# First transfers and the first pair of a transformer block: tables loaded a phase earlier, projections in four banks, GpSimd in the prologue

## The diff under test

Cosine and sine tables and the first raw weights of self-attention are loaded in the first phase into tiles that both phases use (before, the first phase loaded a short piece of the tables, and self-attention the rest). The four projections of pair 0 go to the four banks of `scores`, which is not yet in use. In body(-1) GpSimd makes the low halves of pair 0 and the last sum of the rotation of pair 1. In cross-attention only pair 0's keys and values are loaded ahead of the first swap; the second weight and pairs 1 and 2 follow swaps, and the next phase's weights are loaded at step 2. In feed-forward TensorE starts with the first weight's halves and waits for the second's ahead of its first use.

```diff
@@ -222,7 +222,7 @@
 
-def phase_start(nc, io, keep, sem, k_dram, v_dram):
+def phase_start(nc, io, keep, sem, k_dram, v_dram, ahead):
 
@@ -268,16 +268,15 @@
         w_lo = sb("cx_w_lo", [P, 2, KD * 2 * HALF], F32R)
-        cos = sb("cx_cos", [P, M], F32)
-        sin = sb("cx_sin", [P, M], F32)
+        cos, sin = ahead.tile["cos"], ahead.tile["sin"]
         z = sb("cx_k_rows", [P, HP, B, M], F32)
...
         v_ps = [ps(f"cx_v_ps{u}", [P, hr, P], F32) for u in range(2)]
-        c_in, c_cs, c_stat, c_mom, c_var, c_rs, c_norm, c_turn, c_mod, c_low = (
-            sem(f"cx_{n}") for n in ("in", "cs", "stat", "mom", "var", "rstd", "xn", "turned", "mod", "ylo"))
+        c_in, c_stat, c_mom, c_var, c_rs, c_norm, c_turn, c_mod, c_low = (
+            sem(f"cx_{n}") for n in ("in", "stat", "mom", "var", "rstd", "xn", "turned", "mod", "ylo"))
         s_w = [sem(f"cx_w{n}") for n in range(2)]
@@ -316,8 +315,7 @@
                 sp.dma_start(w_raw[:, 1], io["w_ctx"][1].rearrange("p k z r m -> p (k z r m)")).then_inc(s_w[1], 16)
-                for dst, src in ((cos[:], io["cos"][:, 0:M]), (sin[:], io["sin"][:, 0:M])):
-                    sp.dma_start(dst, src).then_inc(c_cs, 16)
+                ahead.load(sp)
 
@@ -357,7 +355,7 @@
                     rows_n = z_swap[:, half(n)].rearrange("p h b m -> p (h b) m")
-                    nc.gpsimd.tensor_tensor(rows_n, rows_n, sin[:].unsqueeze(1).to_broadcast([P, hr * B, M]),
+                    nc.gpsimd.tensor_tensor(rows_n, rows_n, sin[:, 0:M].unsqueeze(1).to_broadcast([P, hr * B, M]),
                                             ALU.mult).then_inc(s_sin, 1)
@@ -367,7 +365,7 @@
                     normalised(g)
-                pool.wait_ge(c_cs, 32)
+                pool.wait_ge(ahead.loaded, ahead.total)
                 sine(0)
@@ -547,11 +545,11 @@
                 def cosines(n):
-                    dve.wait_ge(c_cs, 32)
+                    dve.wait_ge(ahead.loaded, ahead.total)
                     dve.wait_ge(s_evac, 2 * (n + 1))
...
                     rows_n = z[:, half(n)].rearrange("p h b m -> p (h b) m")
-                    nc.vector.tensor_tensor(rows_n, rows_n, cos[:].unsqueeze(1).to_broadcast([P, hr * B, M]), ALU.mult) \
+                    nc.vector.tensor_tensor(rows_n, rows_n, cos[:, 0:M].unsqueeze(1).to_broadcast([P, hr * B, M]), ALU.mult) \
                       .then_inc(s_cos, 1)
@@ -589,20 +587,17 @@
 
-def phase_self_attention(nc, io, keep, sem, o_dram, wqk_split, wv_split):
+def phase_self_attention(nc, io, keep, sem, o_dram, wqk_split, wv_split, ahead):
 
...
 
-        wqk_raw = sb("wqk_raw", [P, KD, 2, P], F32)
+        wqk_raw, wv_raw, cos, sin = (ahead.tile[n] for n in ("wqk_raw", "wv_raw", "cos", "sin"))
         wqk_hi = sb("wqk_hi", [P, KD, 2, P], F32R)
         wqk_lo = sb("wqk_lo", [P, KD, 2, P], F32R)
-        wv_raw = sb("wv_raw", [P, KD, 2 * P], F32)
         wv_hi = sb("wv_hi", [P, KD, 2 * P], F32R)
         wv_lo = sb("wv_lo", [P, KD, 2 * P], F32R)
-        cos = sb("cos", [P, N], F32)
-        sin = sb("sin", [P, N], F32)
         z = [sb("q_rows", [P, N], F32), sb("k_rows", [P, N], F32)]
@@ -629,9 +624,8 @@
         n_const = 4
-        s_table = sem("sa_table")
         s_wqk, s_wv = (Counter(sem(f"sa_{n}"), 2, 16) for n in ("wqk", "wv"))
-        s_qkraw, s_vraw = (Counter(sem(f"sa_{n}"), 1, 16) for n in ("qkraw", "vraw"))
+        s_qkraw, s_vraw = (Counter(sem(f"sa_{n}"), 1, 16, start=-16) for n in ("qkraw", "vraw"))
         s_qkhi, s_qklo, s_vhi, s_vlo = (Counter(sem(f"sa_{n}"), 1) for n in ("qkhi", "qklo", "vhi", "vlo"))
@@ -673,11 +667,15 @@
                 kind, i, ahead = jobs[n]
-                if real(t + ahead):
+                if real(t + ahead) and (kind != "proj" or t + ahead):
                     break
...
         first_scans = 2 * KT - 2
+
+        def proj_bank(p, i):
+
+            return scores[:, i // 2, i % 2] if p == 0 else work[:]
 
@@ -783,10 +781,6 @@
 
-                qk_raw(0)
-                v_raw(0)
-                sp.dma_start(cos[:], io["cos"]).then_inc(s_table, 16)
-                sp.dma_start(sin[:], io["sin"]).then_inc(s_table, 16)
                 qk_store(0)
@@ -808,7 +802,7 @@
                     for m, (w, x, k) in enumerate(steps):
-                        mm = nc.tensor.matmul(work[:], w[:, k, zz], x[:, k, first:first + HALF], start=(m == 0),
+                        mm = nc.tensor.matmul(proj_bank(p, i), w[:, k, zz], x[:, k, first:first + HALF], start=(m == 0),
                                               stop=(m == len(steps) - 1))
@@ -832,6 +826,9 @@
                     if not real(p):
+                        return
+                    if kind == "proj" and p == 0:
+                        projection(i, p)
                         return
@@ -928,7 +925,7 @@
                         act.wait_ge(s_swap[i // 2].sem, s_swap[i // 2].at(p - 1, 2))
-                    nc.scalar.activation(z[i // 2][:, half(i % 2)], work[:], ACT.Copy).then_inc(s_zread.sem, 1)
+                    nc.scalar.activation(z[i // 2][:, half(i % 2)], proj_bank(p, i), ACT.Copy).then_inc(s_zread.sem, 1)
 
@@ -957,15 +954,15 @@
                 def high_qk(p):
-                    after(act, s_qkraw, p, 1)
                     if p:
+                        after(act, s_qkraw, p, 1)
                         after(act, s_proj, p - 1, 4)
...
                 def high_v(g):
-                    after(act, s_vraw, g, 1)
                     if g:
+                        after(act, s_vraw, g, 1)
                         after(act, s_vproj, 2 * g - 1, 2)
@@ -1030,7 +1027,7 @@
                     after(dve, s_zread, p, i + 1)
-                    nc.vector.tensor_tensor(z_cos[i // 2][:, half(i % 2)], work[:], cos[:, half(i % 2)], ALU.mult) \
+                    nc.vector.tensor_tensor(z_cos[i // 2][:, half(i % 2)], proj_bank(p, i), cos[:, half(i % 2)], ALU.mult) \
                       .then_inc(s_cos.sem, 1)
@@ -1063,17 +1060,17 @@
                         top(t, s, 0)
-                        if s == 1 and real(t + 1):
+                        if s == 1 and real(t + 1) and t >= 0:
                             low(0, t + 1, 1 - u)
-                        if s == 3 and real(t + 1):
+                        if s == 3 and real(t + 1) and t >= 0:
                             low(1, t + 1, 1 - u)
-                        if s == 5 and real(t + 2):
+                        if s == 5 and real(t + 2) and t != -1:
                             rope_add(0, t + 2)
...
                             low_qk(t + 3)
-                        if s == 7 and real(t + 2):
+                        if s == 7 and real(t + 2) and t != -1:
                             rope_add(1, t + 2)
@@ -1103,17 +1100,25 @@
                 low_v(0)
-                dve.wait_ge(s_table, 32)
                 after(dve, s_mask, 0, 0)
...
             def _(pool):
-                pool.wait_ge(s_table, 32)
 
...
                     nc.gpsimd.tensor_tensor(z_rot[n][:], z_rot[n][:], sin[:], ALU.mult).then_inc(s_sin.sem, 1)
+
+                def first_low(n):
+                    after(pool, s_hi, 0, n + 1)
+                    nc.gpsimd.tensor_tensor((q_lo, k_lo)[n][0][:], z_rot[n][:], as_f32((q_hi, k_hi)[n][0][:]), ALU.subtract) \
+                      .then_inc(s_lo.sem, 1)
+
+                def second_rope(n):
+                    after(pool, s_cos, 1, 2 * n + 2)
+                    after(pool, s_sin, 1, n + 1)
+                    nc.gpsimd.tensor_tensor(z_rot[n][:], z_rot[n][:], z_cos[n][:], ALU.add).then_inc(s_rope.sem, 1)
 
@@ -1130,10 +1135,14 @@
                     for s in range(STEPS):
+                        if t == -1 and s in (1, 3):
+                            first_low(s // 2)
                         if s == 4 and real(t + 2):
...
                             sine(1, t + 2)
+                        if t == -1 and s in (5, 7):
+                            second_rope(s // 2 - 2)
                         if real(t):
@@ -1400,17 +1409,20 @@
                     sp.dma_start(dst, src).then_inc(s_in, 16)
-                weights(1)
                 sp.wait_ge(s_zero, 2 * RING)
-                for t in range(3):
-                    load(t)
-                next_weights.load(sp)
+                load(0)
                 for t in steps:
+                    if t == 2:
+                        next_weights.load(sp)
                     if real(t + 2):
...
                             sp.dma_start(z_swap[t % 2][par:P:2], z[t % 2][1 - par:P:2]).then_inc(s_swap[t % 2].sem, 16)
+                    if t == -2:
+                        weights(1)
+                    if t in (-2, -1):
+                        load(t + 3)
                     if real(t - 3):
@@ -1665,8 +1677,6 @@
                 pe.sem_inc(s_mm.sem, tiles)
-                pe.wait_ge(s_w_hi, 2)
-                pe.wait_ge(s_w_lo, 2)
 
@@ -1691,11 +1701,16 @@
                         hidden_products(g, i)
+                        if first and i == skew:
```

(16 more changed lines are left out.)

## The computation

```python
attn_in = _adaln(x, cond, ln1_w, ln1_b, g1_w, g1_b, b1_w, b1_b)
x = _attn(attn_in, attn_in, sa_wq, sa_wkv, sa_wo, sa_bo) + x
cross_in = _adaln(x, cond, ln1_w, ln1_b, g1_w, g1_b, b1_w, b1_b)
ctx_n = _ln(context, ca_lnc_w, ca_lnc_b)
x = _attn(cross_in, ctx_n, ca_wq, ca_wkv, ca_wo, ca_bo) + x
ffn_in = _adaln(x, cond, ln2_w, ln2_b, g2_w, g2_b, b2_w, b2_b)
h = jax.nn.gelu(ffn_in @ ff_w1 + ff_b1, approximate=False)
x = h @ ff_w2 + ff_b2 + x
# _attn: q, k, v = projections; rope on q and k; softmax(q k^T / 8) v; times wo, plus bo
```

## Where the time went without the edit

| | before |
|---|---|
| median of 3 runs | 2361.28 us (2355.34 to 2364.29) |
| profiled execution, its own time | 2355.79 us |
| its span | 2354.0 us |
| PE, DVE, ACT, POOL busy | 92%, 64%, 47%, 73% |
| DMA engines busy in the first two of 40 slices (58.9 us each) | 40%, 40%, at 140 and 152 GB/s |
| row swap, from issue to landing (median) | q 2.3, k 2.6, cross-attention's q 2.4 us |

### Its profile

One profiled execution on the slowest core, in us unless ns is written; L12 is line 12 of the kernel. 1 busy time (PEld: TensorE's weight loads), 2 busy tenths in 40 slices (PEclk: granted clock), 3 DMA queues, 4 the chain that ended last, 5 costly groups with the idle time before them and its releaser, 6 DMA issues. The chain is left out here.

```text
span 2354.0 us, 34988 instructions
## 1 busy us (share of the span) xinstructions
PE 2172.8 (92%) x13356; PEld 1443.3 (61%) x13356; DVE 1517.6 (64%) x1749; ACT 1108.1 (47%) x1115; POOL 1723.1 (73%) x784
## 2 busy tenths in 40 slices
PE   5489999999999999999999999997695999597998
PEld 4245555555555555555555555553694888597888
DVE  5476767666676667666766676671694999596322
ACT  4234544454445444544454445443343566344544
POOL 8248888898889888988888888897355999353111
PEclk9689999999999999999999999998897999898999
DMA  4411211211121112112211121111642554541000
GB/s 140 152 59 45 86 51 64 82 63 46 64 73 63 55 63 82 56 49 74 69 55 64 58 79 54 55 37 37 223 163 100 180 173 168 189 162 36 18 27 27
DMA packets 127991, 196.62 MB, mean 84 GB/s; under 512 B 37040, under 2 KB 92080, under 8 KB 123504
## 3 DMA queue, kind: packets, MB, share of 16 engines
q1 hardware_dynamic: 127856, 194.77, 24.4%
HBM read 95.64 MB, written 47.71 MB: 61 GB/s over the span
## 5 line engine op out<-in xcount | busy, mean ns | idle before, releaser
L1128 POOL TENSOR_TENSOR sums<-sums,probs 128x1024 f32<-128x1024 f32 x384 | 990.9, 2580 | 174.0 <-ACT probs L925 149.0
L1016 DVE TENSOR_REDUCE maxima<-tops 128x2 f32<-128x1024 f32 x505 | 618.8, 1225 | 471.5 <-PE tops L861 468.7
L925 ACT ACTIVATE probs<-scores 128x2048 f32<-128x2048 f32 x256 | 480.5, 1877 | 506.1 <-PE scores L882 506.1
L896 PE MATMUL o_ps<-probs,v_tokens 128*64 128x512 f32 x2048 | 492.5, 602 | 0.0
L896 PEld LDWEIGHTS o_ps<-probs,v_tokens 128*64 128x64 f32 x2048 | 129.9, 136 | 251.3 <-issue 251.0
L861 PE MATMUL tops<-k_hi,q_hi 64*128 64x512 f32 x1010 | 227.7, 447 | 8.0 <-DVE maxima L1016 7.2
L878 PE MATMUL scores<-q_hi,k_hi 64*128 64x512 f32 x1024 | 202.4, 391 | 3.5 <-DVE maxima L1016 3.0
L878 PE MATMUL scores<-q_hi,k_lo 64*128 64x512 f32 x1024 | 202.4, 391 | 0.0
L878 PE MATMUL scores<-q_lo,k_hi 64*128 64x512 f32 x1024 | 201.5, 389 | 0.0
L1123 POOL TENSOR_TENSOR sums<-probs 128x1024 f32<-128x1024 f32 x64 | 154.5, 2414 | 13.2 <-ACT probs L925 13.2
L882 PE MATMUL scores<-neg_max,fold_ones 64*128 64x512 f32 x1024 | 160.8, 391 | 0.0
(11 more groups left out here) (188 smaller groups left out, 4730.5 us busy)
## 6 DMA issues: line engine op xcount, KB each, us to landing
q_rotated<-q_rows SPq DMA_DIRECT2D x64, 256.0 KB, 2.3
k_rotated<-k_rows SPq DMA_DIRECT2D x64, 256.0 KB, 2.6
divisor<-inv_d SPq DMA_DIRECT2D x64, 256.0 KB, 3.9
o_self<-o_raw SPq DMA_DIRECT2D x32, 512.0 KB, 2.9
po_o_raw<-o_self SPq DMA_DIRECT2D x16, 1024.0 KB, 4.8
ca_q_swapped<-ca_q_rows SPq DMA_DIRECT2D x64, 256.0 KB, 2.4
o_cross<-ca_o_sb SPq DMA_DIRECT2D x32, 512.0 KB, 3.1
pc_o_raw<-o_cross SPq DMA_DIRECT2D x16, 1024.0 KB, 4.8
```

The costliest lines, as they stand in the source:

```text
L896: mm = nc.tensor.matmul(o_ps[head[h]], tokens[:, 2 * kp + j, dims], probs[s % 2][:, j, h], start=(s % 4 == 0 and j == 0), stop=(s % 4 == 3 ...
L925: nc.scalar.activation(probs[s % 2][:], scores[:], ACT.Exp, scale=SCALE).then_inc(s_exp.sem, 1)
L1016: nc.vector.tensor_reduce(maxima[:, qt // 4, j, :, qt % 4:qt % 4 + 1], scan_bank(p, n), AX.X, ALU.max) \
L1128: nc.gpsimd.tensor_tensor(sums[hf][:], sums[hf][:], probs[s % 2][:, j], ALU.add) \
```

## Timing with the edit

Faster: a run takes 0.97% less time than it did.

The change took 2336.09 us (median of 4 executions, 2335.73 to 2337.92) against 2360.14 us before (4 executions, 2355.34 to 2364.29): a ratio of 0.9903, 95% interval 0.9887 to 0.9919, 19 to 27 us faster. The profiled execution took 2335.73 us. The executions of before scatter by 9 us, those of the change by 2 us; the profiled one of before (2355.79 us) lies at the low end of its own, so the two traces differ by 20.0 us and the medians by 24.1 us. What follows explains the 20.0; the other 4.1 us lie within that scatter.

What follows compares the result with a forecast made beforehand. With TensorE busy 92% of the span, waits removed at stage starts should come off nearly one for one: 9.5 + 2 + 8 - 2 + 2 = 19.5 us, early loads perhaps costing 0 to 5; forecast 2342 us, range 2332 to 2353.

Steps and rivals of the forecast that it cites:

- copy and cosine: Self-attention start: the first pair's four projections share one bank, each waiting for its copy and cosine; no separate size.
- The k swap of the first pair: Self-attention start: last row swap, issued at 105.69 us, would go out near 96, 9.5 us earlier in all.
- 2.9 us per projection: Self-attention start: one projection with handover takes 2.9 us, so in four banks the four end some 11 us after starting.
- the first scans, which look for the row maxima, follow that swap: Self-attention start: the first scans follow the last row swap, itself predicted 9.5 us earlier.
- the worst case: Late x tiles, GpSimd slowing VectorE in the first pair and a stalled cross-attention swap leave 2366 us; slower had chance 0.03.
- GpSimd's four passes: Self-attention start: GpSimd takes four passes off VectorE during the first scans (2.4 us each against 1.2), winning 2 us.
- Cross-attention, predicted 8 us: Cross-attention start: with fewer loads ahead of the first swap, GpSimd starts near 1789 instead of 1797.02, 8 us earlier.
- less 2 for the weight load amid the steps: Cross-attention: the weight load, moved in among the steps, may give back 2 us.
- Feed-forward, predicted 2 us: Feed-forward start: TensorE no longer waits for the second weight's low half, gaining 2 us of a 10.43 us wait.
- The first phase, predicted to lose 0 to 5 us: First phase: 1.5 MB of tables and weights ahead of x loads, DMA engines 40% busy, may cost 0 to 5 us.

## Review

### Why the prediction was right, and where its terms were off

I had predicted 2342 us (2332 to 2353) and faster by over 0.5% with a chance of 0.82; the time came down from 2360.14 to 2336.09 us.

**The main cause.** The gain comes from the starts of three stages, where TensorE had been waiting. The largest piece is the start of self-attention, 13.3 of the 20.0 us between the two traces; all of it is there at the scores of the first scored pair's second step, and the rest of the stage passes it on (in the runs that change one part, the gain at that step and that of the whole stage differ by up to 1.4 us). The largest part of that piece is that the first pair's four projections no longer take turns in one PSUM bank. With one bank put back the kernel took 2343.32 us, 7.2 us over the change (6.4 us in the stage itself); four banks alone, added to the kernel before, brought 2350.81 us against 2355.98 (4.4 us in the stage). Early loads were worth 2.1 us of the stage (with them put back the kernel took 2340.72 us) and GpSimd's help 2.1 us (without it 2337.9 us). These three add up to 10.6 of 13.3.

**What the three leave over.** Banks and early loads remove partly the same waits, so taking away only one of them shows less than its share. It shows at the last row swap of the first pair, the DMA that exchanges k's rows for the rotation, counted from the stage's start: the change brought it 12.8 us forward, one bank put back takes 5.5 of that away and late loads 2.7, which leaves 4.5. With one bank and late loads, as before, the first cosine waits for the mask and TensorE waits 3.43 us for it; with one bank and early loads it waits 1.48 us. And the last two projections come 4.34 us apart at half clock in the first case and 3.07 us apart at full clock in the second. That is 2.0 and 2.5 us. I had read the mask's wait as the bank's: I named copy and cosine, not what the first cosine waited for.

**The k swap of the first pair, predicted 9.5 us earlier: it was 13.0.** I had taken 2.9 us per projection, at the pace of the trace of before. There TensorE was busy 2.9 of 5 us at 1.2 GHz; in the change it was busy throughout, its granted clock rose to 2.4 GHz after 4.4 us, and all four projections took 7.9 us, not 11. The step that I left out is that the clock could rise once the waits were gone.

**That the first scans, which look for the row maxima, follow that swap: only in part.** They came 9.7 us earlier. The 3.3 us between went to VectorE and GpSimd passes that ran into each other: the k sum started 1.2 us later behind the swap, since GpSimd's sine pass for k took 3.24 us instead of 2.40 and VectorE's weight split 2.84 instead of 0.69; and the sum itself took 3.38 us instead of 1.23, beside GpSimd's pass for q's low half, which lasted until 101.61 us (the sum ended 1.09 us after that, at 102.70). With this GpSimd pass left out the sum took 1.21 us. I had named such a collision only as a thing of the worst case and left it out of the sum.

**GpSimd's four passes, predicted to win 2 us: 2.1 us.** The amount is right, but it is a balance of things I had not priced. Without the help the first scan comes 1.7 us sooner, because no GpSimd pass holds the k sum. From the first scan to the first scores it then takes 30.9 us instead of 29.0, and from the first scores to those of the second step 5.57 us instead of 4.20. The latter goes with TensorE's clock: in the four traces with the help TensorE waits 1.3 to 1.8 us ahead of the first scores and the step takes 4.20 to 4.22 us; in the four without it waits 2.3 to 3.1 us, part of the step runs at half clock, and it takes 5.57 to 5.74 us. First scores and those of the second step, before and then in the change:

```profile
144.76 0.50 PE L878 MATMUL scores<-q_hi,k_hi 64*128 64x512 f32 x2 [3.02 <-DVE maxima L1016]
...
147.71 0.80 PE L811 MATMUL work<-xt_hi,wqk_hi 128*128 128x512 f32 x1
...
150.50 0.39 PE L878 MATMUL scores<-q_hi,k_hi 64*128 64x512 f32 x2
```

```profile
132.84 0.49 PE L875 MATMUL scores<-q_hi,k_hi 64*128 64x512 f32 x2 [1.39 <-DVE maxima L1013]
...
135.12 0.50 PE L805 MATMUL work<-xt_hi,wqk_hi 128*128 128x512 f32 x1
...
137.04 0.39 PE L875 MATMUL scores<-q_hi,k_hi 64*128 64x512 f32 x2
```

The projection's first matmul takes 0.80 us before and 0.50 us in the change. So the lead of 9.7 us at the first scan is 11.9 at the first scores and 13.5 one step on.

**Cross-attention, predicted 8 us less 2 for the weight load amid the steps: 4.9.** GpSimd's first pass came 7.5 us sooner within the stage, close to what I had read: half because the first swap was issued 3.7 us earlier, half because its data landed sooner behind the issue. The give-back is real too, 2.6 us, but its stated cause was wrong: with the 1 MB load moved behind the last step GpSimd's fifth and seventh sine passes waited for their swaps as in the change (0.96 and 1.08 us), and the kernel took 2341.58 us, since the next phase then waits for its weights. With the new order alone in the kernel before, the stage takes 254.3 us as well, so the slips come with the new order and not with the other changes. What holds those swaps is only in part read. Ahead of the fifth pass, TensorE's transposes come after 2.60 us of idling in the change, 2.59 us with the new order alone, 1.08 us before; each time they wait for a GpSimd pass. The transposes ran at half clock in the change (1.97 us) and at full clock with the new order alone (1.10 us), and the fifth pass waited in both (1.05 and 1.13 us), so the clock is not the reason. Ahead of the seventh, VectorE's split of a weight ran beside a GpSimd pass and took 2.07 us instead of 0.53. How the 2.6 us divide is not settled.

**Feed-forward, predicted 2 us: 1.8 between the two traces.** TensorE's idle time ahead of the first matmul fell by 2.7 us, from 10.43 to 7.71. The projection stage ahead of it took 123.6 to 124.4 us in four traces with that change (that of the kernel with the weights loaded last is left aside), 126.2 to 127.2 us in three without, 2.6 us apart in the means.

**The first phase, predicted to lose 0 to 5 us to 1.5 MB of early loads: nothing.** It took 82.6 us in the change and 82.8 before, and 83.2 to 83.9 us in the other runs, with those loads or without.

**How much of the hit is luck.** I had added 11.5 us for self-attention, 6 for cross-attention and 2 for feed-forward, 19.5 in all; the traces show 13.3, 4.9 and 1.8, together 20.0. That the sums are this close is partly luck: the swap's lead was 3.5 us larger than I had said and the way from swap to scan 3.3 us longer, which cancels. The medians differ by 24.1 us; that the traces show only 20.0 lies in the scatter of the kernel before and is not explained here.

### What to carry to other kernels

Where a pipeline has a prologue, look for buffers that its steady state will use and that still stand idle there: here a chain of compute, copy, compute through one bank became back-to-back work, and TensorE's clock rose earlier as well. Look too at what the first step of such a chain waits for: here 2 us of it were a mask's load, not the bank, and two changes that remove the same wait don't add up. A pass handed from VectorE to GpSimd is priced by what VectorE runs from SBUF in the same microseconds, not by the two durations alone. And in a queue that issues in order, put first what the first consumer needs, then check by the gaps some steps later how much of that lead lasts.

### What the runs showed of the hardware

Where VectorE and GpSimd passes that both read two SBUF tensors met in self-attention's start, they did not slow each other in proportion; one of them stood until the other was done. In the change:

```profile
95.41 1.23 DVE L1036 TENSOR_TENSOR q_rotated<-q_rotated,q_cos 128x1024 f32<-128x1024 f32 x1 [2.07 <-POOL q_rotated L1111]
95.60 3.24 POOL L1111 TENSOR_TENSOR k_rotated<-k_rotated,first_sin 128x1024 f32<-128x1024 f32 x1 [0.30 <-DMA k_rotated<-k_rows]
96.55 2.84 DVE L1054 TENSOR_TENSOR wqk_lo<-first_wqk_raw,wqk_hi 128x512 fp32r<-128x512 f32 x1
```

GpSimd's k sine pass, started beside VectorE's q sum (until 96.64), took 3.24 us instead of some 2.4; VectorE's weight split, started at 96.55, took 2.84 us instead of 0.69 and ended 0.55 us after GpSimd's pass; and the k sum took 3.38 us as told above. The Trainium skill (SBUF — State Buffer, section "Who interferes with whom") states that a VectorE instruction with two SBUF inputs contends with a GpSimd instruction that reads SBUF, and calls the contention an exclusive lock; that the loser waits for the whole instruction it says of VectorE's two-port modes. These traces agree and show the full wait for passes with two SBUF inputs too, and the run without GpSimd's help, with 1.21 us for the same k sum, shows it from the other side.

I had not expected the same four projections through one bank to run at two clocks. In the kernel before they ran at 1.2 GHz (three windows of 5 us at 0.50); in the run with the bank put back the third and fourth ran at 2.4 GHz, and 4.3 us per projection became 3.1. The second of the waits between them was 1.41 us in both, as was the third, but the first was 3.43 us before (3.89 us with cross-attention's new order alone, where the projections ran at 1.2 GHz too) and 1.48 us with the bank put back. No run shows whether that longer first wait is what kept the clock down. The Trainium skill (TensorE: Matmul & The Clock Gate, section "Part 1: The HAM clock gate (the "warmup" mystery)") describes the two levels, the lower one after idling; both traces agree with it on the levels, and neither isolates why the one rose and the other not.
